# The lane one-hots of a second sort: from ScalarE's squares to one VectorE equality

### What does this kernel compute?

```python
x = x + gnn(layernorm(x), W, bias, src, dst, edge_weight)      # 3125 nodes, 53125 edges, 256 columns
x = x + ffn(layernorm(x)[None], ..., edge_index)[0]

def gnn(x, W, bias, row, col, val):
    msgs = (x @ W)[col] * val[:, None]
    return segment_sum(msgs, row, 3125) + bias

def ffn(...):
    # graph attention over 32768 edges of edge_index and a loop per node gives scores for 4 experts,
    # the softmax over segments of dst needs these edges grouped by dst;
    # top 2 of 4 experts, each gelu(x @ W1 + b1) @ W2 + b2, weighted and summed
```

### What was edited?

The lane one-hots `ol1` of the second graph are made on VectorE, by one `is_equal` between a ramp and a 16-bit copy of the low keys (`lo2_h`, one cast more before the stage), laid out in pairs of columns as the first graph's lane one-hots are. ScalarE's squares and rectification, and their semaphore, go. TensorE reads the columns out of the pairs, and the semaphore of the counts (`cnt_mm`) starts at 2, as VectorE now waits for a side to come free.

```diff
@@ -287,7 +288,8 @@
         S1, _ = part(big_m, n_, [U, P])
         cnt = [part(big_m, i * NT * NG, [NT, NG])[0] for i in range(6)]
         cnt_i, _ = part(big_m, 6 * NT * NG, [NT, NG], I32)
-        ol1, _ = part(big_m, 0, [2, CG, P], BF16)
+        ol1, _ = part(big_m, 0, [2, CG * P], BF16)
+        ol1 = ol1.rearrange("p s (h l e) -> p s h l e", l=P, e=2)
         by_g = [part(big_g, i * NT * NG, [NG, NT])[0] for i in range(3)]
         key2 = sb("key2", [P, C2], I32)
         src2 = sb("src2", [P, C2], I32)
@@ -625,26 +627,12 @@
                 nc.scalar.activation(group_T[:, :, :], turned.rearrange("p (v l) -> p v l", v=PARTS),
                                      ACT.Copy).then_inc(S["group_T_copied"], 1)
 
-            def squares(g, side):
-
-                for u in range(CG):
-                    last = nc.scalar.activation(ol1[:, side, u, :], iota16[:, 0:P], ACT.Square, scale=-1.0, bias=lo2[:, ds(g * CG + u, 1)])
-                last.then_inc(S["squares_ready"], 1)
-
-            def sort_turn(g, side, first=False):
-
-                if not first:
-                    group_leaves(g - 1, 1 - side)
-                squares(g, side)
-                if not first:
-                    group_T_leaves(g - 1)
-                act.wait_ge(S["squares_ready"], g + 1)
-
-                nc.scalar.activation(ol1[:, side, :, :], ol1[:, side, :, :], ACT.Relu, scale=-2.0, bias=ones[:, 0:1]).then_inc(S["ol_ready"], 1)
-                if not first:
-                    counts_leave(g - 1)
-
-            sort_turn(0, 0, True)
+            def sort_turn(g, side):
+
+                group_leaves(g - 1, 1 - side)
+                group_T_leaves(g - 1)
+                counts_leave(g - 1)
+
             sort_turn(1, 1)
             with act.Fori(1, NG // 2) as i:
                 for side in range(2):
@@ -829,7 +817,7 @@
             pe.nop().then_inc(S["moved_mm"], 2)
             pe.nop().then_inc(S["group_T_mm"], 1)
             pe.nop().then_inc(S["slots_free"], U)
-            pe.nop().then_inc(S["cnt_mm"], 1)
+            pe.nop().then_inc(S["cnt_mm"], 2)
             pe.nop().then_inc(S["perm_used"], SUBS)
             pe.nop().then_inc(S["r_mm"], 2)
             pe.nop().then_inc(S["down_mm"], 2 * TB)
@@ -887,7 +875,7 @@
                 pe.wait_ge(S["ol_ready"], g + 1)
                 pe.wait_ge(S["cnt_copied"], g + 1)
                 for u in range(CG):
-                    last = nc.tensor.matmul(bank[0][:, u * NT:(u + 1) * NT], ol1[:, side, u, :],
+                    last = nc.tensor.matmul(bank[0][:, u * NT:(u + 1) * NT], ol1[:, side, u // 2, :, u % 2],
                                             OH[:, ds(g * CG + u, 1), :].rearrange("p a t -> p (a t)"), start=True, stop=True)
                 last.then_inc(S["cnt_mm"], 1)
 
@@ -1242,6 +1230,7 @@
             steps.mark(V.tensor_copy(lo2[:, 0:C2], key2[:, :]))
             steps.done(V.tensor_copy(hi2[:, 0:C2], key_tile))
             steps.done(V.tensor_scalar(keyc2[:, 0:C2], hi2[:, 0:C2], float(P), MIDDLE, ALU.mult, ALU.subtract))
+            steps.mark(V.tensor_copy(lo2_h, lo2))
             steps.done(V.tensor_tensor(keyc2[:, 0:C2], keyc2[:, 0:C2], lo2[:, 0:C2], ALU.add))
             dve.nop().then_inc(S["keys_ready"], 1)
             dve.wait_ge(S["geq_mm"], 1)
@@ -1283,6 +1272,10 @@
                     last = V.tensor_tensor(pay_oh[:, v, :].rearrange("p (h l e) -> p h l e", l=L, e=2), shaped(ochunk, L),
                                            spread(pay16[:, v, col], L), ALU.mult)
                 last.then_inc(S["hots_ready"], 1)
+                dve.wait_ge(S["cnt_mm"], g + 1)
+                V.tensor_tensor(ol1[:, side, :, :, :], iota2[:, :, :].unsqueeze(1).to_broadcast([P, CG // 2, P, 2]),
+                                lo2_h[:, g * CG:(g + 1) * CG].rearrange("p (h e) -> p h e", e=2).unsqueeze(2).to_broadcast([P, CG // 2, P, 2]),
+                                ALU.is_equal).then_inc(S["ol_ready"], 1)
                 V.tensor_tensor(OH[:, g * CG:(g + 1) * CG, :], iota16[:, 0:NT].unsqueeze(1).to_broadcast([P, CG, NT]),
                                 hi2[:, g * CG:(g + 1) * CG].unsqueeze(2).to_broadcast([P, CG, NT]), ALU.is_equal).then_inc(S["tile_hots_ready"], 1)
```

More of the change, by code:

```diff
@@ L229, in gnn_moe_kernel @@
         hi2, n_ = part(region, n_, [C2T])
+        lo2_h, n_ = part(region, n_, [C2T], F16)
         assert n_ <= n_tiled
@@ L342, in gnn_moe_kernel @@
             bias_added ranks_done keys_ready tile_hots_ready
-            squares_ready ol_ready cnt_mm cnt_copied tot2_ready base2_mm places_ready
+            ol_ready cnt_mm cnt_copied tot2_ready base2_mm places_ready
             keys_T keys_T_copied key_rows_sent olT_squares olT_ready ranked r_mm r_used
@@ L617, in counts_leave @@
             def counts_leave(g):
-                act.wait_ge(S["cnt_mm"], g + 2)
+                act.wait_ge(S["cnt_mm"], g + 3)
                 nc.scalar.activation(CT[:, ds(g * CG, CG), :], bank[0][:, 0:CG * NT].rearrange("p (u t) -> p u t", u=CG),
```

### Where does the old version spend its time?

The page is one execution under the profiler, slowest core; times in us unless marked ns, Lnnn a source line. Parts: engine busy times, 40 slices in busy tenths (PEclk is TensorE's granted clock), DMA queues, the critical chain, the costliest instruction groups (busy, mean ns, idle before and its releaser), DMA issues. The chain is left out here.

```text
span 1439.8 us, 21992 instructions
## 1 busy us (share of the span) xinstructions
PE 1037.5 (72%) x4298; PEld 692.0 (48%) x4298; DVE 889.1 (62%) x2754; ACT 760.7 (53%) x1863; POOL 740.2 (51%) x803
## 2 busy tenths in 40 slices
PE   1568898578899887776667759999999980047244
PEld 0345555356667664443333356766766750036122
DVE  7999886777877777877877662111111111586187
ACT  4477999647767767999889523233233230012010
POOL 1140000657777777777777503777777777200600
PEclk9988889667866777989999857999999995578555
DMA  4020000435555543333333530212212210003381
GB/s 127 18 78 1 0 0 0 128 104 189 192 169 192 177 162 103 105 105 102 106 104 104 87 117 13 54 45 48 54 39 54 53 40 10 4 15 129 112 300 62
DMA packets 72676, 126.09 MB, mean 88 GB/s; under 512 B 20612, under 2 KB 51138, under 8 KB 72514
## 3 DMA queue, kind: packets, MB, share of 16 engines
q0 software_dynamic: 31088, 64.94, 17.1%
q1 hardware_dynamic: 38412, 57.59, 11.8%
q10 hardware_dynamic: 3142, 3.20, 0.7%
HBM read 102.18 MB, written 23.49 MB: 87 GB/s over the span
## 5 line engine op out<-in xcount | busy, mean ns | idle before, releaser
L500 POOL DMA_INDIRECT big_m<-h_rows,region x440 | 421.3, 957 | 295.5 <-issue 211.3
L927 PE MATMUL bank<-big_m 128*128 128x256 f32 x880 | 329.2, 497 | 125.5 <-DMA big_m<-h_rows,region 92.0
L500 POOL DMA_INDIRECT gat_slot<-gat_rows,src_sorted x282 | 266.1, 944 | 150.8 <-issue 80.5
L927 PEld LDWEIGHTS bank<-big_m 128*128 128x128 f32 x880 | 185.0, 240 | 244.9 <-DVE xs L1322 110.7
L1322 DVE TENSOR_TENSOR xs<-xs,bank 128x256 f32 x440 | 182.5, 415 | 122.2 <-PE bank L927 97.5
L1444 DVE COPY big_g<-gat_slot 128x24 f32 x282 | 55.8, 198 | 303.9 <-DMA gat_slot<-gat_rows,src_sorted 303.1
L1001 PE MATMUL bank<-big_w,big_h 128*128 128x256 f32 x800 | 185.2, 392 | 4.3 <-ACT big_y L732 3.7
L992 PE MATMUL bank<-big_t,big_w 128*128 (+2 forms) x448 | 177.7, 552 | 0.7 <-ACT big_g L579 0.7
L1001 PEld LDWEIGHTS bank<-big_w,big_h 128*128 128x128 f32 x800 | 157.3, 197 | 34.7 <-issue 12.2
L723 ACT ACTIVATE big_h<-bank,b_sb 128x512 f32<-128x512 f32 (+1 forms) x112 | 71.3, 641 | 100.6 <-PE bank L992 99.6
L992 PEld LDWEIGHTS bank<-big_t,big_w 128*128 128x128 f32 x448 | 81.3, 192 | 86.4 <-issue 85.1
(11 more groups left out here) (310 smaller groups left out, 1483.4 us busy)
## 6 DMA issues: line engine op xcount, KB each, us to landing
big_t<-gat_key_rows SPq DMA_DIRECT2D x24, 768.0 KB, 4.8
expert_rows<-big_y SPq DMA_DIRECT2D x24, 512.0 KB, 3.0
big_m<-h_rows,region POOLq DMA_INDIRECT x440, 2.8
big_w<-expert_rows SPq DMA_DIRECT2D x11, 512.0 KB, 6.2
gat_slot<-gat_rows,src_sorted POOLq DMA_INDIRECT x282, 2.4
big_w<-in_L_ffn_W SPq DMA_DIRECT2D x8, 512.0 KB, 7.6
big_h<-expert_rows SPq DMA_DIRECT2D x8, 512.0 KB, 4.8
gat_sums<-big_g POOLq DMA_DIRECT2D x1, 3372.0 KB, 10.6
```

The lines of the kernel that those rows point to most:

```text
L500: pool.indirect_dma_start(rows[:, k % slots, :], None, table, bass.IndirectOffsetOnAxis(ap=numbers[:, k:k + 1], axis=0)).then_inc(landed[k ...
L927: nc.tensor.matmul(agg_bank(u), S1[:, u, :], msgs[:, u, :], start=True, stop=True).then_inc(S["slots_free"], 1)
```

### How long did it take before?

| | before |
|---|---|
| median of 3 runs | 1442.27 us (1442.24 to 1443.84) |
| the profiled execution, its own time | 1441.58 us |
| its span in the profile | 1439.8 us |
| busy over the span: PE, DVE, ACT, POOL | 1037.5, 889.1, 760.7, 740.2 us |
| stage of the move turns, first lane equality to first unpacking | 100.41 to 255.15 us |
| DVE in the stage: payloads (L1283), lane equality (L1279), chunk (L1281), tile (L1286), ogc (L1260) | 71.6, 30.1, 19.0, 9.9, 5.3 us |
| DVE idle in the stage before L1260, ended by PE | 10.6 us |
| ACT in the stage: squares (L631), rectification (L643) | 85.8 us (x288), 35.3 us (x16) |
| 18 squares of one turn, from first start to last end | 5.36 us |
| the stage's first sum of 26 columns on PE | 6.43 us |
| granted TensorE clock, 100 to 120 us, 180 to 200 us | 0.64, 0.90 |

### Faster or slower?

The kernel needs nearly the same time, 0.32% more.

| | before | after |
|---|---|---|
| median of 7 runs each | 1442.24 us (1441.44 to 1443.84) | 1447.19 us (1444.67 to 1448.23) |
| profiled span | 1439.8 us | 1445.9 us |
| VectorE, ScalarE busy over the span | 889.1, 760.7 us | 908.4, 645.7 us |
| stage of the move turns, first lane equality to first unpacking | 154.7 us | 158.5 us |

The ratio of after to before is 1.0032, with a 95% interval of 1.0022 to 1.0042: 5.0 us slower by the medians. ScalarE has 115 us less to do, and the kernel loses.

A forecast was written before the change was run, and what follows sets the result against it. VectorE's turn of 9.5 us was to bound the move turns; 250.6 + 3.9 + 3.4 = 257.9 us put the edge lists 2.8 us later, a loss passed on. Forecast 1445.7 us, 8 times in 10 between 1442.3 and 1449.5 us.

The forecast's parts named there:

- VectorE's new turn: Move turns on VectorE: one more equality, estimated at 1.3 us, lengthens the turn from 8.2 to 9.5 us.
- the end of the last payload: Move turns: fifteen turns of 9.5 us and 7.5 us from a start near 100.6 us end at 250.6 us.
- start its last sum at once: TensorE, last group: its sum no longer waits for ScalarE, so 9.6 us shrink to 4.5 us.
- the tail behind it: From the last sum's end to the edge lists: 3.4 us instead of 5.2 us, with ScalarE free.
- The likeliest case: End of the stage: with a last sum of 3.9 us the edge lists come at 257.9 us, 2.8 us later.
- the bad case: Last sum on TensorE runs like the stage's first, 6.43 us at low granted clock: up to 5.4 us later.
- the prediction's strongest way to the other side: Stage behind absorbs the delay, or the tail shortens more: time stays near 1442 us; within 0.2% given 0.37.

### Why was the prediction right?

**The main cause.** The lane one-hots were moved from one engine that was nearly the limit to another that was nearly the limit too, and the second had the less room. VectorE's turn grew from 8.20 to 9.46 us by an equality of 1.35 us, and it became the engine that sets the pace. With that equality left out of fourteen of the sixteen turns, and ScalarE's work gone, the stage (from the first lane equality to the first unpacking of the edge lists) took 140.4 us and the kernel 1428.8 us; with it in all turns the stage took 158.5 us and the kernel 1447.2 us, and before the change 154.7 and 1442.2 us. So freeing ScalarE was worth 14.4 us of stage, and the fourteen equalities with what else differed took 18.1 us back: 16.5 in VectorE's turns (thirteen of the equalities lie ahead of the last payload, at 1.26 us a turn) and 1.6 in the clock of one sum, of which more below. The balance of 3.8 us in the stage is the greater part of the kernel's loss of 5.0 us; without that sum it is 2.2 us.

**What paced the stage before** was mostly ScalarE. It copied the sums of two groups out at 114.75 us and fifteen turns later at 251.83 us, 9.14 us a turn, while VectorE needed 8.20 us and waited out the rest (10.6 us over the stage). ScalarE itself waited 7.4 us over the stage for TensorE's transposes, so the 9.14 us are not its work alone. The first such copy before and after, and ScalarE's group with the wait (100 to 255 us, before):

```profile
114.75 0.42 ACT L614 ACTIVATE group_sb<-bank 128x304 bf16<-128x304 f32 x1 [6.72 <-PE bank L868]
```

```profile
116.15 0.42 ACT L616 ACTIVATE group_sb<-bank 128x304 bf16<-128x304 f32 x1 [15.33 <-PE bank L856]
```

```profile
L625 ACT ACTIVATE group_T<-bank 76x512 bf16<-76x512 bf16 x16 | 9.4, 588 | 7.4 <-PE bank L875 7.4
```

TensorE's counts of one turn, released by ScalarE's copy, are seen here in the timeline before:

```profile
243.62 2.51 PE L890 MATMUL bank<-big_w,big_m 128*128 x18 [0.70 <-ACT big_w L619]
```

Against 9.14 us on one engine the change puts 9.46 us on the other. Counted at ScalarE's copies in both kernels it is 9.14 against 9.39 us (116.15 to 256.96 us), and fifteen times the 0.25 us are the 3.7 us by which the stage grew. That is the comparison to make, and the step of the prediction that set VectorE's new turn at 9.5 us from the rate of a like equality was right (9.46). It placed the end of the last payload 150.0 us after the stage's start; it was 149.65 us.

**ScalarE's relief was credited only at the end of the stage.** The prediction said that TensorE would start its last sum at once instead of about 5 us late, and that the tail behind it would take 3.4 us instead of 5.2. Measured: 0.1 us and 3.3 us. But the relief isn't needed for this once VectorE is the limit: with ScalarE's squares and rectification put back unused the last sum also started 0.25 us after the payloads, the tail took 3.55 us, and the kernel took 1447.6 us. It is VectorE's slower turn that gave ScalarE the time to catch up. ScalarE's squares and rectification cost 14.4 us of stage beside a VectorE turn of 8.2 us and 0.4 us beside one of 9.46 us, where nobody waited for their result.

**The term that was sized wrong is the last sum.** The likeliest case took it at 3.9 us, as before, and kept 6.4 us as the bad case; it took 5.5 us, 1.6 us more. The granted clock of these stretches tells it. Each row has the stretch, its length, the busy time (and instructions) of TensorE, its weight loads, VectorE, ScalarE and GpSimd, then the clock, and what the DMA engines did. Before, and after the change:

```profile
246.00:250.00 4.00, 4.00 (x33) 2.91 (x33) 0.00 (x0) 4.00 (x13) 0.00 (x0) 1.00 0.00 0
```

```profile
251.40:257.00 5.60, 5.59 (x32) 3.71 (x33) 2.00 (x3) 1.06 (x3) 0.00 (x0) 0.70 0.00 0
```

Before, the whole sum ran at the full granted clock, 2.4 GHz, right behind 2.5 us of counts. After, TensorE had idled 2.00 us for VectorE, and a part of the sum ran at the low level, 1.2 GHz. The wait alone doesn't decide it. With the equality left out of fourteen turns TensorE idled 2.22 us ahead of its last sum and still ran it at 1.00, in 3.9 us; with ScalarE's work put back the sum came right behind the counts and took 5.5 us at 0.70:

```profile
233.60:237.60 4.00, 3.92 (x31) 2.87 (x32) 0.80 (x3) 1.03 (x2) 0.00 (x0) 1.00 0.00 0
```

```profile
250.20:255.80 5.60, 5.60 (x33) 3.69 (x33) 1.81 (x3) 5.35 (x12) 0.00 (x0) 0.70 0.00 0
```

The same sum runs in all sixteen turns, and the traces say how often it is fast: it took 3.9 us in 6 turns before and in 4 after, and 5.2 to 6.6 us in all others. So the prediction's likeliest case took the rarer value, which the trace before happened to show in its last turn. In all three profiled executions with the equality in every turn the last sum took 5.5 us; whether that belongs to the schedule or to chance is open. In numbers: the prediction's terms give a stage of 157.3 us, 1.2 us under the measured 158.5, and the 1.6 us of this sum are more than all of that. They also give a kernel of 1445.1 us, and no term is named for the 0.6 us up to the forecast of 1445.7; the median came out at 1447.2 us, 2.1 us over the sum.

**The rest of the 5 us.** In the profiled execution the stage started 1.3 us later than before. Of this 0.2 us is the cast to 16 bits; the rest arose ahead of 96 us, in code that the change doesn't touch. In the three kernels made from the changed one, which have the cast too, the stage started at 100.36 to 100.51 us, as before. So the late start is most likely scatter of one execution. From the first unpacking to the end of the span it took 1184.7 us before, 1185.7 after, 1184.2 with the equality left out of fourteen turns, 1186.9 with ScalarE's work put back and 1187.8 with the one-hots laid out plainly, without pairs. The stage behind absorbed nothing, which was the prediction's strongest way to the other side; the one to three microseconds by which it grew in three of the four are not attributed.

**Pairs.** The same 2304 comparisons took 1.35 us in pairs of columns and 2.55 us with the key repeated by step 0 along the innermost axis, and the kernel 1465.4 us in this plain layout. The Trainium skill, "VectorE: DVE Perf Modes", section "What auto-detection actually checks", has it that the double rate needs every tensor 16-bit with step 1; this case's traces agree, 0.59 ns a column in pairs (innermost step 1) against 1.11 ns with the step 0. TensorE paid nothing for reading its weights out of the pairs: its count weights took 97 ns each in pairs and 96 ns plain.

### What carries over to other kernels?

Before work is moved from one engine to another in a pipelined loop, compare the turn of the receiver after the move with the turn that the loop has now, not with the giver's busy time: here 9.46 us against 9.14 us, whatever ScalarE was spared. An engine's idle time in such a loop (0.7 to 0.9 us a turn on VectorE) is the budget, and an operation of 1.35 us overdraws it every turn. Where both engines are near the limit, the prize (here 13 us under the kernel before, with the equality still in two turns) asks for the work to get cheaper or to go elsewhere, which no run here tried; a run with the work left out on both tells how large it is.

### What did the runs show of the hardware that was not expected?

The eighteen count products of one turn took 2.5 us before and also with ScalarE's work put back (there from the same pairs as in the changed kernel), and 0.6 to 1.6 us in the changed kernel. In the first two TensorE mostly stood waiting for ScalarE's copy right before them, as in the row at 243.62 us above; in the changed kernel that copy was long done and they followed the moves without a wait:

```profile
239.69 0.61 PE L878 MATMUL bank<-big_w,big_m 128*128 x18
...
247.93 1.49 PE L878 MATMUL bank<-big_w,big_m 128*128 x18
```

The last group's eighteen, which stand outside the loop with fixed addresses, took 0.60 or 0.61 us in every kernel, in the kernel before behind a wait of 1.35 us for ScalarE. In the changed kernel the counts of the loop took 1.5 to 1.6 us behind a sum of 3.9 us and 0.6 us behind one of 6.6 us. All this would fit an instruction stream of 0.14 us a product (2.5 us over eighteen), with the addresses worked out in the loop, that runs ahead while TensorE is busy and can't while it is held at a wait. That is an explanation and not shown: no run here changed the addresses or the wait alone. If it holds, ScalarE's lateness cost TensorE about 1 to 2 us a turn beyond the wait that the trace shows.
